# The last tile of a block without mixing, rows of maxima and late denominators in the places of the scores, the bias row's low part later

### Which function is being tuned?

```python
for i in range(4):                                   # the blocks
    y = cond_layer_norm(x, cond, s1_w[i], ...)       # scale and bias per node
    q, k, v = y @ wq[i] + bq[i], y @ wk[i] + bk[i], y @ wv[i] + bv[i]   # 4 heads of 128
    scores = einsum('ehd,ehd->eh', q[src], k[dst])
    ex = exp(scores - segment_max(scores, src)[src])
    attn = ex / segment_sum(ex, src)[src]
    x = x + segment_sum(attn[:, :, None] * v[dst], src) @ wo[i] + bo[i]
    y = cond_layer_norm(x, cond, s2_w[i], ...)
    x = x + relu(y @ m_w1[i] + m_b1[i]) @ m_w2[i] + m_b2[i]
...
w = einsum('rb,bio->rio', att, basis)                # the mixing: 2 relations, 30 bases
```

### What does the change do?

Three things change. The mixing beside the last of the 10 tiles of a block is dropped in the blocks that have a successor, and its bases are spread over the first nine tiles. Rows of maxima of heads 0 to 2 go to banks 0 to 2 and the late denominators of all heads to bank 3, in place of slots in banks 6 and 7, under semaphores of their own: TensorE waits for the copies of the row (`row_copied`) before the next head's first scores, and for the reading of the late denominators (`sums_read`) before it writes their bank again. The low part of the bias row (32x512 values, both inputs in SBUF) moves on VectorE from the block's start to behind the first layer norm.

```diff
--- before.py
+++ after.py
@@ -82,7 +82,7 @@
             g["proj"].setdefault(h, []).extend(w.take() for _ in PARTS[part])
 
     def max_row(h):
-        if h < HEADS:
+        if h == HEADS - 1:
             g["mrow"][h] = [w.take() for _ in range(3)]
 
     if first:
@@ -100,7 +100,7 @@
         early = w.take()
         project(h + 2, 0)
         project(h + 2, 4)
-        g["den"][h] = (early, w.take())
+        g["den"][h] = early
         project(h + 2, 5)
         max_row(h + 1)
         project(h + 2, 2)
@@ -250,6 +250,16 @@
         o_ps = ps[:, 2048:3072]
         o_halves = in_banks(128, 2048)
 
+        def row_ps(h, n, g, parts, cols, c0=0):
+            if h == HEADS - 1:
+                return lin_ps(g["mrow"][h][n], parts, cols, c0)
+            return ps[0:parts, 512 * n + c0:512 * n + c0 + cols]
+
+        def den_ps(h, half, g, cols, c0):
+            if half == 0:
+                return lin_ps(g["den"][h], P, cols, c0)
+            return ps[0:P, 3 * 512 + c0:3 * 512 + c0 + cols]
+
         def scale_ps(t):
             return ps[0:P, (t % 2) * 1024:(t % 2) * 1024 + D]
 
@@ -258,6 +268,9 @@
 
 
         lin_full = sem("lin_full")
+        row_full = sem("row_full")
+        row_copied = sem("row_copied")
+        late_sums = sem("late_sums")
         lin_empty = [sem(f"lin_empty{s}") for s in range(2)]
         consts_set = sem("consts_set")
         edges_in = sem("edges_in")
@@ -917,8 +930,6 @@
                         tile_scale(k, t - 2)
                     if t < T - 1 and beside is not None:
                         beside(t)
-                if beside is not None:
-                    beside(T - 1)
 
             first = plan_block(walk, True)
 
@@ -1055,9 +1066,6 @@
                 low_parts(0, None, None if i else two_counts)
                 if i == 0:
                     matrices_low(1, 2)
-                dve.wait_ge(bias_hi, i + 1)
-                V.tensor_tensor(bias_r[32:64, :], brow[32:64, 2, :], bias_r[32:64, :].bitcast(F32),
-                                ALU.subtract).then_inc(bias_made, 1)
                 dve.wait_ge(blkc_in, at(i, 32, 32))
                 for t in range(T):
                     if i == 0:
@@ -1090,9 +1098,14 @@
                                            in1=x[:, t, :], op0=ALU.mult, op1=ALU.add).then_inc(lin_empty[job.slot], 1)
 
                 def reciprocals(h, half):
-                    job, t0, t1 = g["den"][h][half], DEN_TILES[half][0], DEN_TILES[half][-1] + 1
-                    dve.wait_ge(lin_full, job.full)
-                    V.tensor_scalar(rden[:, t0:t1], lin_ps(job, P, t1 - t0, t0), 1.0e-30, None, ALU.max).then_inc(lin_empty[job.slot], 1)
+                    job, t0, t1 = g["den"][h], DEN_TILES[half][0], DEN_TILES[half][-1] + 1
+                    if half == 0:
+                        dve.wait_ge(lin_full, job.full)
+                    else:
+                        dve.wait_ge(late_sums, at(i, HEADS, h + 1))
+                    read = V.tensor_scalar(rden[:, t0:t1], den_ps(h, half, g, t1 - t0, t0), 1.0e-30, None, ALU.max)
+                    if half == 0:
+                        read.then_inc(lin_empty[job.slot], 1)
                     V.drain()
                     V.reciprocal(rden[:, t0:t1], rden[:, t0:t1])
                     return V.drain()
@@ -1113,8 +1126,11 @@
                 for h in range(HEADS):
                     if h == 1:
                         dve.wait_ge(xbias_done, i + 1)
-                    for job in g["mrow"][h][-2:]:
-                        dve.wait_ge(lin_empty[job.slot], job.emptied)
+                    if h == HEADS - 1:
+                        for job in g["mrow"][h][-2:]:
+                            dve.wait_ge(lin_empty[job.slot], job.emptied)
+                    else:
+                        dve.wait_ge(row_copied, at(i, 3 * HEADS - 3, 3 * h + 3))
                     for j in range(2 * T):
 
                         n = h * 2 * T + j
@@ -1154,6 +1170,9 @@
                         V.drain().then_inc(lite_mixed, 1)
 
                 norm_tiles(2 * i + 1, lambda t: add_out(HEADS - 1, t))
+                dve.wait_ge(bias_hi, i + 1)
+                V.tensor_tensor(bias_r[32:64, :], brow[32:64, 2, :], bias_r[32:64, :].bitcast(F32),
+                                ALU.subtract).then_inc(bias_made, 1)
                 if i == 0:
                     dve.wait_ge(att_in, 16)
                 mix_lite(0, EARLY // 2)
@@ -1170,7 +1189,8 @@
 
                 def mix_at(t):
                     late = BASES - EARLY
-                    mix_lite(EARLY + late * t // T, EARLY + late * (t + 1) // T)
+                    n = T - 1 if i + 1 < BLOCKS else T
+                    mix_lite(EARLY + late * t // n, EARLY + late * (t + 1) // n)
 
                 if i + 1 < BLOCKS:
                     norm_tiles(2 * i + 2, add_down, mix_at)
@@ -1437,12 +1457,19 @@
                         act.wait_ge(mneg_ready, T)
                         for b in (5, 6):
                             act.wait_ge(crow_out[b], 16 * len(range(b, T, TURNED)))
-                    for n, job in enumerate(g["mrow"][h]):
+                    for n in range(3):
                         t0, t1 = 4 * n, min(4 * n + 4, T)
-                        act.wait_ge(lin_full, job.full)
-                        A.activation(shift[:, t0 * P:t1 * P].rearrange("o (t n) -> o t n", n=P),
-                                     lin_ps(job, P, (t1 - t0) * (P + 1)).rearrange("o (t n) -> o t n", n=P + 1)[:, :, 0:P],
-                                     ACT.Copy).then_inc(lin_empty[job.slot], 1)
+                        if h == HEADS - 1:
+                            act.wait_ge(lin_full, g["mrow"][h][n].full)
+                        else:
+                            act.wait_ge(row_full, at(i, 3 * HEADS - 3, 3 * h + n + 1))
+                        copy = A.activation(shift[:, t0 * P:t1 * P].rearrange("o (t n) -> o t n", n=P),
+                                     row_ps(h, n, g, P, (t1 - t0) * (P + 1)).rearrange("o (t n) -> o t n", n=P + 1)[:, :, 0:P],
+                                     ACT.Copy)
+                        if h == HEADS - 1:
+                            copy.then_inc(lin_empty[g["mrow"][h][n].slot], 1)
+                        else:
+                            copy.then_inc(row_copied, 1)
 
                 def copy_o(h, half):
                     act.wait_ge(pv_done, at(i, EXPS, h * 2 * T + (half + 1) * T))
@@ -1805,14 +1832,17 @@
 
                 def max_row(h):
                     pe.wait_ge(max_ready, at(i, HEADS, h + 1))
-                    for n, job in enumerate(g["mrow"][h]):
-                        reuse(job)
+                    if h and h < HEADS - 1:
+                        pe.wait_ge(shifted, at(i, EXPS, h * 2 * T))
+                    for n in range(3):
+                        if h == HEADS - 1:
+                            reuse(g["mrow"][h][n])
                         tiles = range(4 * n, min(4 * n + 4, T))
                         for t in tiles:
 
-                            last = mm(lin_ps(job, P, P + 1, (t - 4 * n) * (P + 1)), mxr[:, t:t + 1].to_broadcast([P, P]), minus_ident[:],
+                            last = mm(row_ps(h, n, g, P, P + 1, (t - 4 * n) * (P + 1)), mxr[:, t:t + 1].to_broadcast([P, P]), minus_ident[:],
                                       start=True, stop=True)
-                        last.then_inc(lin_full, 1)
+                        last.then_inc(lin_full if h == HEADS - 1 else row_full, 1)
 
                 if i == 0:
                     pe.wait_ge(w_in[1], 16)
@@ -1844,12 +1874,16 @@
                     pe.wait_ge(lin_empty[job.slot], job.emptied)
 
                 def denominators(h, half):
-                    job = g["den"][h][half]
-                    reuse(job)
+                    if half == 0:
+                        reuse(g["den"][h])
+                    else:
+                        pe.wait_ge(shifted, at(i, EXPS, (h + 1) * 2 * T))
+                        if h + 1 < HEADS:
+                            pe.wait_ge(max_done, at(i, MAXES, (h + 2) * 2 * T))
                     pe.wait_ge(psum_done, at(i, EXPS, h * 2 * T + (half + 1) * T))
                     for t in DEN_TILES[half]:
-                        last = mm(lin_ps(job, P, 1, t), pacc[:, t * P:(t + 1) * P], ones_f[0:P, 0:1], start=True, stop=True)
-                    last.then_inc(lin_full, 1)
+                        last = mm(den_ps(h, half, g, 1, t), pacc[:, t * P:(t + 1) * P], ones_f[0:P, 0:1], start=True, stop=True)
+                    last.then_inc(lin_full if half == 0 else late_sums, 1)
 
                 def attended(h, t):
                     job = g["out"][h][t]
@@ -1858,8 +1892,14 @@
 
                 for h in range(HEADS):
                     for j in range(2 * T):
+                        if j == 0 and h < HEADS - 1:
+                            pe.wait_ge(row_copied, at(i, 3 * HEADS - 3, 3 * h + 3))
+                        if j == 1 and h == HEADS - 1:
```

(3 more changed lines are left out.)

### What did one profiled run look like?

How to read it: one execution, slowest core, us unless ns; L and a number is a source line. 1 busy time by engine, 2 the same in 40 slices (tenths; PEclk the granted TensorE clock), 3 DMA queues, 4 the chain that set the end, 5 groups by cost and what they waited for, 6 DMA issues and landing times.

```text
span 3030.6 us, 31334 instructions
## 1 busy us (share of the span) xinstructions
PE 2803.8 (93%) x11232; PEld 1790.0 (59%) x11232; DVE 2060.0 (68%) x3776; ACT 919.7 (30%) x1316; POOL 610.0 (20%) x491
## 2 busy tenths in 40 slices
PE   2999989999799998979998979999899999999999
PEld 0456566665456676546666545667545566456555
DVE  8999877776747786757776765777787876523211
ACT  4668632224212223212222221222322213113221
POOL 0000043340303343023334021334311000000000
PEclk9899999999899999989999989999999999999999
DMA  4000110002200001300000310000235244420001
GB/s 108 1 1 1 41 57 1 28 14 91 73 14 1 28 1 46 111 21 15 1 29 14 115 49 14 1 28 1 90 117 150 70 144 130 125 82 33 14 1 33
DMA packets 74966, 143.63 MB, mean 47 GB/s; under 512 B 11685, under 2 KB 12108, under 8 KB 74813
## 3 DMA queue, kind: packets, MB, share of 16 engines
q1 hardware_dynamic: 69276, 129.61, 14.1%
q0 software_dynamic: 5536, 12.03, 1.2%
HBM read 130.68 MB, written 10.92 MB: 47 GB/s over the span
## 4 chain that ended last, share of the span: by engine, by line
PE 72%; DVE 17%; issue 5%; ACT 4%; DVEq 2%; DMA 1%; POOL 0%; POOLq 0%; ACTq 0%
PE ps L1707 14%; PE ps L1936 11%; PE ps L1965 10%; PE ps L1801 5%; DVE prob L1107 5%; PE ps L1910 5%; PE ps L1609 5%; PE ps L1679 4%; DVE x L1089 3%; PE ps L1627 2%; PE ps L1957 2%; DVE ps L1042 2%; PE ps L1790 2%; PE ps L1775 2%; ACT prob L1477 2%
## 5 line engine op out<-in xcount | busy, mean ns | idle before, releaser
L1707 PE MATMUL ps<-yT,w 128*128 128x416 f32 (+1 forms) x1152 | 430.1, 528 | 64.0 <-DVE qk_lo L1033 51.2
L730 POOL TENSOR_TENSOR pacc<-pacc,prob 125x628 f32<-125x628 f32 (+1 forms) x288 | 405.2, 1407 | 367.5 <-DVE prob L1126 367.5
L1477 ACT ACTIVATE prob<-prob 125x628 f32<-125x628 f32 x320 | 232.9, 728 | 581.6 <-DVE prob L1107 581.6
L1801 PE MATMUL ps<-prob,big 125*128 125x314 f32 x1280 | 392.9, 429 | 13.7 <-DVE prob L1126 12.6
L1707 PEld LDWEIGHTS ps<-yT,w 128*128 128x128 f32 x1152 | 221.4, 195 | 242.8 <-issue 220.5
L1965 PE MATMUL ps<-pieces,counts_r 125*125 125x512 f32 x1400 | 354.8, 408 | 0.0
L1126 DVE SCALAR_TENSOR_TENSOR prob<-prob,typed 125x628 f32<-125x628 f32 x320 | 260.1, 813 | 70.2 <-ACT prob L1477 68.0
L1965 PEld LDWEIGHTS ps<-pieces,counts_r 125*125 125x125 f32 x1400 | 258.4, 186 | 77.3 <-issue 17.4
L1790 PE MATMUL ps<-qk_hi 128*125 128x314 f32 x640 | 270.5, 423 | 14.9 <-DVE prob L1107 14.5
L1801 PEld LDWEIGHTS ps<-prob,big 125*128 125x128 f32 x1280 | 227.9, 190 | 78.1 <-DVE prob L1126 23.8
L1107 DVE TENSOR_TENSOR prob<-ps,shift 125x628 f32<-125x628 f32 x320 | 257.3, 804 | 21.2 <-PE ps L1792 17.7
(11 more groups left out here) (228 smaller groups left out, 4253.9 us busy)
## 6 DMA issues: line engine op xcount, KB each, us to landing
basis<-in_basis SPq DMA_DIRECT2D x160, 256.0 KB, 2.7
lite_ring<-in_basis SPq DMA_DIRECT2D x120, 256.0 KB, 2.7
w<-in_m_w SPq DMA_DIRECT2D x8, 1024.0 KB, 6.6
w<-in_wk SPq DMA_DIRECT2D x5, 1024.0 KB, 5.5
w<-in_wv SPq DMA_DIRECT2D x4, 1024.0 KB, 5.4
oT<-in_cw SPq DMA_DIRECT2D x8, 512.0 KB, 4.4
w<-in_wq SPq DMA_DIRECT2D x4, 1024.0 KB, 5.4
w<-in_wo SPq DMA_DIRECT2D x4, 1024.0 KB, 5.5
```

Source lines behind the costliest of these rows:

```text
L730: nc.gpsimd.tensor_tensor(pacc[:, c0:c0 + nn], pacc[:, c0:c0 + nn], prob[:, n % 3, p0:p0 + nn], ALU.add).then_inc(psum_done, 1)
L1477: A.activation(prob[:, n % 3, :], prob[:, n % 3, :], ACT.Exp, scale=DH ** -0.5).then_inc(exp_done, 1)
L1707: last = mm(lin_ps(job, 128, nn), weight[:, k, m * 128:(m + 1) * 128], lhs[:, k, c0:c0 + nn], start=(k == 0), stop=(k == KD - 1))
L1801: last = mm(o_halves[:, b, :], vrow[:, t, h * DH:(h + 1) * DH], prob[:, n % 3, b * QUARTER:(b + 1) * QUARTER], start=(t == 0), stop=(t == ...
```

### What were the times without the change?

| | before |
|---|---|
| median of 3 runs | 3034.12 us (3032.72 to 3034.18) |
| the profiled execution: its own time, its span | 3032.52 us, 3030.6 us |
| granted TensorE clock, mean of the span | 0.976 |
| PE (TensorE) busy | 2803.8 us, 93% |
| DVE (VectorE) busy | 2060.0 us, 68% |
| ACT (ScalarE) busy | 919.7 us, 30% |
| POOL (GpSimd) busy | 610.0 us, 20% |
| chain that ended last, by engine | PE 72%, DVE 17%, issue 5%, ACT 4%, DVEq 2% |

### Did it help?

Run time went down by 2.4%.

| | before | after |
|---|---|---|
| median | 3033.85 us (4 runs, 3032.72 to 3034.18) | 2962.07 us (4 runs, 2960.82 to 2963.61) |
| profiled execution: its own time, its span | 3032.52 us, 3030.6 us | 2963.61 us, 2961.8 us |
| granted TensorE clock, mean of the span | 0.976 | 0.984 |
| PE busy | 2803.8 us | 2797.1 us |
| DVE busy | 2060.0 us | 2013.2 us |

The ratio is 0.9764, 95% interval 0.9747 to 0.9781: 71.8 us less, and faster. The spans of the two profiled executions differ by 68.8 us; the one after is the slowest of its four. The prediction was 2969 us with a range of 2955 to 2992.

What follows compares the result with a forecast made beforehand. The prediction took TensorE to bound the blocks, so a removed wait of it is time saved. It summed 40 + 8 + 17 to about 65 us less and predicted 2969 us, range 2955 to 2992.

Steps and rivals of the forecast that it cites:

- VectorE's low parts of the projections can follow ScalarE's high parts at once, and GpSimd does not hold them up: At three block boundaries: without the mixing, TensorE's 16 us wait for low parts shrinks, saving 13.5 us each, 40 in all.
- Two bases mixed beside the ninth tile delay the tenth by 0.7 us: Before each block boundary: two bases beside the ninth tile delay the tenth by some 0.7 us, leaving 13.5 us gained.
- Without the long wait the slow matmuls behind it go too: Behind the boundary wait: 32 matmuls, about 3 us too slow, speed up, some 8 us in three boundaries.
- Between heads 17 us, and at most 19: Between heads: waits of 11.0 and 5.0 us vanish, with some 3 us of short waits; 19 at most, 17 counted.
- The new waits cost little, since two projections cover the copies of the row: Between heads: two projections (5.9 us) cover the row's copies, so the new waits cost little; 17 us counted.
- The bias row's low part is worth under 1 us: At the block's start: this operation lies beside waits and its new place has slack; worth under 1 us.

### Why was the prediction right, and which terms were off?

The main cause: at three block boundaries VectorE no longer stands in a mixing that GpSimd holds up, while TensorE waits for it; this makes 42.0 of the 68.8 us between the two profiled executions. From the start of a block's up product to TensorE's first projection behind the wait it was 103.2 us at each boundary, and is 89.16, 89.14 and 89.27 now. With the mixing's move alone the kernel took 2981.67 us against 3033.75. That the hold comes from GpSimd was shown in a kernel that kept the mixing and only started GpSimd's addition of the bias row later: at the first boundary the four mixing operations fell from 18.70 to 7.99 us, TensorE's wait from 16.02 to 5.32, and the time to 3000.54 us.

Step by step:

- *VectorE's low parts of the projections can follow ScalarE's high parts at once, and GpSimd does not hold them up* (40 us): right. TensorE waits 1.96 us at each boundary. The low part that runs inside GpSimd's 11.02 us addition takes 0.65 us, as everywhere else; it reads one input from PSUM. The mixing reads both from SBUF, and one of its operations took 11.44 us beside the same addition, against 0.75 elsewhere. The Trainium skill's page "SBUF — State Buffer", section "Who interferes with whom", says that a VectorE instruction with two SBUF inputs contends with a GpSimd instruction that reads SBUF, and that one with at most one SBUF input does not, outside the fast port modes; both halves agree with these numbers. It also calls the contention an exclusive lock; the mixing operation that began 0.1 us behind the start of the addition and ended 0.5 us behind its end agrees.
- *Two bases mixed beside the ninth tile delay the tenth by 0.7 us* (taken off each boundary): not so. Measured from the up product's start, the tenth tile's addition does come 0.9 us later on VectorE, but TensorE ends its last turn (the transposes of the last tile) 87.2 us behind that start, as before. It had other tiles' turns and two projections to do, so the delay cost nothing. That is why 14.0 us were measured per boundary where 13.5 were forecast.
- *Without the long wait the slow matmuls behind it go too* (8 us): mostly wrong. The 32 matmuls took 14.25, 13.06 and 14.21 us before and 13.12 at each boundary after, where 32 of them take 11.2 at full clock: 2.2 us gained of the 7.9 that there were. In the kernel with the mixing's move alone they took 11.43, 13.12 and 11.43, 5.5 us gained. In the kernel after, the granted clock of the first 4.8 us behind the wait of 1.96 us was 0.64, part of that time at the lower of the two levels (1.2 and 2.4 GHz); the step took for granted that only the long wait lets it fall.
- *Between heads 17 us, and at most 19*: too small. With the rows of maxima and the late denominators alone in their new places the kernel took 3005.87 us against 3033.75, 28 us less, 21 to 32 by its interval; its profiled span is 25.9 us shorter, 1.3 of them at the boundaries. The step counted the idle time that the trace lists. Of the eight handoffs with projections, from one head's late denominators to the next head's first scores, seven became 2.4 us shorter with the whole change, where the idle time listed in each was 1.86. Ten small matmuls in a run took 1.53 us, four and six apart 0.87 each, and the stretches overlap more where no wait stands between them. The eighth handoff became 4.1 us shorter and the first rows of the last three blocks 1.9, 3.6 and 1.9; in each of the two large ones the projections behind the row had taken 7.55 us before, at a granted clock of 0.78, against 5.9 elsewhere. These add up to 28.6 us, 4.0 more than is left of the whole gain; the difference lies in the first block, whose handoffs gained 6.6 us while all up to its up product gained 2.3. What took it there was not found.
- *The new waits cost little, since two projections cover the copies of the row*: right. The copies were done at 947.25 us in the handoff that was read, and the next scores began at 951.59, right behind the projections.
- *The bias row's low part is worth under 1 us*: in the kernel that moved the mixing alone, that operation took 0.68 us and VectorE then waited 1.50 us for TensorE, so at the boundary it is hidden where it was. It was not timed alone.

Of the 68.8 us between the two profiled spans, 42.0 are the waits at the boundaries and 2.2 the faster matmuls behind them; the remaining 24.6 lie before the up products of the four blocks, 2.3, 7.7, 7.6 and 6.9 us. The forecast had 40, 8 and 17. So the largest term was right with its mechanism, but that the sum of 65 us came out so near the measured 71.8 is in part luck: a clock term 5.8 us too large and a term between heads 7.6 us too small nearly cancelled.

### What carries over to other kernels?

When a cheap operation fills a wait on one engine, look at what the neighbour engine does in that moment: the last tile's four mixing operations take 3 us elsewhere and took 18.7 us where they stood. Sort operations by where their inputs lie, and put those with two SBUF inputs away from long GpSimd operations when something waits behind them. And when waits inside a run of matmuls go, expect more than their idle time: here 2.43 us for 1.86 listed.

### What did the hardware show that was not expected?

The length of TensorE's idle time did not by itself decide whether its clock fell. After the same wait of 1.96 us at the first boundary, with small matmuls ahead of it at full clock, the first matmuls of the kernel after ran at a mean granted clock of 0.64, and those of a kernel in which the mixing alone was moved at 1.00. Three stretches, first of the kernel after, then of the one with the mixing alone (window and its length, busy time of the engines with counts, PEclk, DMA share, GB/s):

```profile
808.50:810.80 2.30, 0.37 (x4) 0.18 (x3) 0.77 (x2) 1.59 (x3) 2.16 (x2) 1.00 0.00 0
810.80:815.60 4.80, 4.77 (x9) 2.53 (x10) 0.44 (x1) 0.01 (x1) 4.50 (x2) 0.64 0.00 0
815.60:823.90 8.30, 8.30 (x25) 4.46 (x24) 1.96 (x3) 1.81 (x3) 7.15 (x1) 1.00 0.00 0
```

```profile
812.80:814.80 2.00, 0.07 (x1) 0.01 (x1) 0.78 (x2) 1.59 (x3) 1.86 (x2) 1.00 0.00 0
814.80:818.00 3.20, 3.18 (x9) 1.80 (x10) 0.43 (x1) 0.11 (x1) 2.90 (x2) 1.00 0.00 0
818.00:826.00 8.00, 8.00 (x24) 4.34 (x23) 1.95 (x3) 1.72 (x3) 8.00 (x1) 1.00 0.00 0
```

The 32 projections took 13.12 us in the one and 11.43 in the other. In the kernel with the mixing alone they took 13.12 again at the second boundary, with a wait as long, and 11.43 at the third. In the kernel before, at the second boundary, they took no more than that, 13.06 us, behind a wait of 16 us. What decides it was not found.
